# Four graph layers on eight cores: other PSUM units for the first head's tiles, and rho's small tile and the softmax sums moved up

## The chip, the cores and the metric

The kernel runs on one Trainium2 chip, on 8 cores, each with one graph of the batch of eight. The cores share nothing but the memory system; the program is the same on all. The metric is the device time of one execution, taken on the slowest core, in microseconds. Engines: TensorE (matmuls), VectorE, ScalarE, GpSimd, and SyncE, whose queue starts all transfers.

## The reference

Per graph x is 1024 x 128 and adj 1024 x 1024 (non-negative, mostly zero). Each layer starts with h = relu(layernorm(x)) and adds its result to x:

```python
x = x + mlp(h + adj @ h)                                   # L0: 128 -> 256 -> 128
x = x + relu(norm_adj @ h @ W.T + b)                       # L1: degree-normalised
x = x + attention(h, edge=adj, mask=adj)                   # L2: 8 heads of width 16
x = x + mean over 4 heads of elu(coefs_h @ fts_h + bias + h)   # L3
```

In L2 the scores of a head are `q k / 4 + W_e[h] * adj`, masked where adj is 0, then a softmax over the row. In L3

```python
coefs = alpha * softmax(leaky_relu(f1[n] + f2[m], 0.2) + mask) + (1 - alpha) * softmax(adj)
```

## The kernel before, in words

The nodes are cut into T = 8 tiles of 128. The program of each engine is written out by hand and engines meet at semaphores. PSUM is used as four units U[0] to U[3] of 128 x 1024 numbers. The list at lines 48 to 123 (`use(unit, key)`) assigns each result to a unit, in the order in which that unit is filled; `wait_free(key)` (line 325) lets TensorE wait until the earlier reader has given the unit back, `filled` and `wait_full` tell a reader that it is full, `freed` that it has been read. The unit of a tile therefore decides for which earlier reader TensorE waits.

**Head maxima (L2, from about 63 to 123 us).** The softmax needs a shift for each row and head. For each of the H = 8 heads TensorE makes eight row tiles of `q k` (lines 897 to 921), 128 x 1024 each. Tiles 0 and 1 (`DIRECT = 2`) are read by VectorE straight from PSUM (`direct_max`, line 1315), with the mask added on the way. To the other six TensorE adds the mask by a product with the identity (line 918); ScalarE copies them out as bf16 (line 628), and VectorE takes their maximum in six folds (`fold`, line 1301). The order of the tiles is `max_order(h)`: 0 2 1 3 4 5 6 7 in the first head, 0 2 3 4 1 5 6 7 in the others. The units come from `MAX_UNITS` (line 71): 2 1 2 1 for the first four tiles of the first head, then 0 3 2 1 over and over.

In the first head keys and queries are also split into bf16 parts. After its second and its fourth tile TensorE subtracts the part taken so far (`take_out`, line 870), from units 0 (keys) and 3 (queries); VectorE casts the key residual out of unit 0 (`k_bits`, line 1288), ScalarE the query residual out of unit 3 (`q_bits`, line 609). Units 0 and 3 are so held through these first tiles. VectorE's order there is: direct maximum of tile 0, cast 1, direct maximum of tile 1, cast 2, a reciprocal, the mask of tile 7, the first fold (lines 1332 to 1345). ScalarE's is: copy of tile 2, residual 1, copy of tile 3, residual 2, copies of tiles 4 to 7.

From h = 1 on VectorE's order in a head is: direct maximum of its first tile, two folds of the head before, direct maximum of tile 1, first fold of this head, three folds of the head before. After five heads it also makes the shifts of heads 0 to 3 (`shifts_of`, line 1323). After the sixth head (h = 5) TensorE turns them (`turn_shifts(0)`, line 889) into the result "maxT" 0, which lies on unit 2; ScalarE copies it out (`shift_row`, line 570) after the sixth head's tiles, and only then is unit 2 free for a tile of the next head.

**Scores (about 124 to 195 us).** Score tiles on units 0 and 1, mixed with the edge term by VectorE (line 1369), exponentiated by ScalarE, multiplied with the values by TensorE.

**Last layer (from about 210 us).** TensorE's queue (lines 1046 to 1078) interleaves `softmax_adj(j)` (line 1033: two halves of hN times exp(adj), summed over j on unit 2, the result "ca"), and `features(t)` (line 1042), with three small things in between: the transpose of the maxima of f2, their broadcast ("f2b"), and the transpose of rho. rho is exp(-0.8 f1x), 128 x 32 numbers; ScalarE makes it (line 689), VectorE clips it at 1 (line 1455), TensorE turns it (line 1072), ScalarE copies it out (line 692), SyncE writes it to memory (line 425) and reads each head's row back, broadcast to 128 partitions (line 430). `f1x` (line 1451) is what frees the result "f12", and `f2m` (line 1452) the result "f2b". ScalarE's order around it: exponentials of tiles (`exp_adj`), `penalty(0)`, `penalty(1)`, a column of ones, td and dj (lines 687, 688), rho, `penalty(2)`, the copy of the turned rho, the other penalties.

Then the four heads: for head h and tile j ScalarE scales rho (`scaled_rho`, line 696), VectorE makes the weights from it (line 1504), TensorE multiplies them with the values (`weigh`, line 1090; line 1091 in the profile), into units h % 2 and 2. In the first head ScalarE copies the sums "ca" from unit 2 (line 726) after its first scaled tile; TensorE's `base` products (line 1087), two ahead of the stream of `weigh` and two within, wait for this copy. `base(0)` lies on unit 3, `base(1)` on unit 1, which features 6 must have left; VectorE reads features 6 and 7 after its first weight tile (line 1497).

Of the kernel before, what the change touches and what calls it, by code (L numbers as in the profile page):

```python
# [11 lines left out]
ACT = mybir.ActivationFunctionType  # L12
# [7 lines left out]
LEAK = 0.2  # L20
# [4 lines left out]
def graph_layers(nc, x_in, adj_rows, adj_cols, small_in, early_in, late_in, turned_in, out, scratch, shifts, rho_row, sizes):  # L25

    _, T, D = x_in.shape
    N = T * P
    C1, H, H3 = sizes["hidden"] // P, sizes["heads"], sizes["gat_heads"]
# [20 lines left out]
    def use(unit, *key):  # L50
        uses[key] = (unit, count[unit])
        count[unit] += 1
# [15 lines left out]
    use(3, "q", 1)  # L68

    DIRECT = 2  # L70
    MAX_UNITS = [2, 1] + [[2, 1, 0, 3][n % 4] for n in range(H * T - 2)]

    def max_order(h):
        return [0, 2, 3, 4, 1, 5, 6, 7] if h else [0, 2, 1, 3, 4, 5, 6, 7]

    for h in range(H):
        for i, t in enumerate(max_order(h)):
            use(MAX_UNITS[h * T + i], "max", h, t)
            if (h, i) == (0, 3):
# [23 lines left out]
    EARLY = 2  # L103
# [25 lines left out]
    with ExitStack() as ctx:  # L129
        def sb(name, shape, dt=F32):  # L130
            return ctx.enter_context(nc.sbuf_tensor(name, shape, dt))

        def sem(name):
            return ctx.enter_context(nc.semaphore(name))

        U = [ctx.enter_context(nc.psum_tensor(f"U{i}", [P, N], F32)) for i in range(4)]
# [75 lines left out]
        caT = sb("caT", [P, N])  # L212
# [14 lines left out]
        f1x = sb("f1x", [P, T, H3])  # L227
        rhoN = sb("rhoN", [P, H3, T])
# [69 lines left out]
        tile_used = sem("tile_used")  # L298
        f2_part = sem("f2_part")
        rho_small = sem("rho_small")  # L300
# [19 lines left out]
        def wait_full(eng, *key):  # L320
            u, n = uses[key]
            eng.wait_ge(full[u], n + 1)
            return U[u]
# [6 lines left out]
        def wait_read(eng, *key):  # L330

            u, n = uses[key]
            eng.wait_ge(free[u], n + 2)
# [23 lines left out]
        def freed(ins, *key):  # L357
            return ins.then_inc(free[uses[key][0]], 1)

        def filled(ins, *key):  # L360
            return ins.then_inc(full[uses[key][0]], 1)
# [3 lines left out]
        W0 = T * H + T  # L365
# [156 lines left out]
        def _(act):  # L522
# [113 lines left out]
            for b, (j, g) in enumerate(BLOCKS[:-1]):  # L636
                for h4 in range(HG):
                    n = b * HG + h4
# [22 lines left out]
            def penalty(j):  # L661
                act.wait_ge(weights, E0 + j + 1)
                nc.scalar.activation(adjT[:, j, :], adjT[:, j, :], ACT.Exp, scale=PENALTY).then_inc(k_ready, 1)
# [19 lines left out]
            for j in range(EARLY):  # L683
                penalty(j)
            nc.scalar.activation(vals[:, :, :, P], one.unsqueeze(1).to_broadcast([P, T, H3]), ACT.Copy).then_inc(ones_col, 1)
            wait_read(act, "f2b")
            nc.scalar.activation(td[:, :, :], f2m[:, :, :], ACT.Exp)
            nc.scalar.activation(dj[:, :, :], f2m[:, :, :], ACT.Exp, scale=LEAK).then_inc(decays, 1)
            nc.scalar.activation(rhoN[:, :, :].rearrange("p h t -> p t h"), f1x[:, :, :], ACT.Exp, scale=-(1.0 - LEAK)).then_inc(rho_small, 1)
            penalty(EARLY)  # L690
            u = wait_full(act, "rho")
            freed(nc.scalar.activation(rho_rows, u[0:H3 * T, 0:P], ACT.Copy), "rho")
            for j in range(EARLY + 1, T):
                penalty(j)

            def scaled_rho(h, j):
# [15 lines left out]
            def scaled_sums(h):  # L712
# [6 lines left out]
                        freed(ins, "acc", h)  # L719
                ins.then_inc(scaled, 1)  # L720

            for h in range(H3):
                for j in range(T):
                    if (h, j) == (0, 1):
                        act.wait_ge(tile_used, W0)
                        freed(nc.scalar.activation(caT[:, :], U[2][:, :], ACT.Copy), "ca")
                    if h >= 2 and j == 3:
                        elu_exp(h - 2)
                    scaled_rho(h, j)
                if h:  # L730
                    scaled_sums(h - 1)
            h = H3 - 1
# [8 lines left out]
        def _(pe):  # L741
# [4 lines left out]
            def half(ap, i):  # L746
                return ap[:, i * HALF:(i + 1) * HALF]
# [100 lines left out]
            for k in range(2):  # L848
# [3 lines left out]
                for t in range(HT):  # L852
                    n = k * HT + t
# [88 lines left out]
            for b, (j, g) in enumerate(BLOCKS[:-1]):  # L942
                if j == 0:
                    pe.wait_ge(shift_in[g], 16)
                for h4 in range(HG):
                    h = HG * g + h4
# [86 lines left out]
            def softmax_adj(j):  # L1033
                u = wait_free("ca") if j == 0 else U[uses[("ca",)][0]]
                wait_normalised(pe, 3, j)
                pe.wait_ge(weights, E0 + j + 1)
                for k in range(NH):
                    last = pe.matmul(half(u, k), hN[:, j, :], half(ring[:, j, :], k), start=(j == 0), stop=(j == T - 1),  # L1038
                                     skip_group_check=True)
                last.then_inc(tile_used, 1)  # L1040

            def features(t):
                u = wait_free("fts", t)
                filled(pe.matmul(u[:, 0:H3 * P], hT[:, t * P:(t + 1) * P], fields["w3"], start=True, stop=True), "fts", t)  # L1044
# [21 lines left out]
            made("f2t")  # L1066
            filled(pe.matmul(u[:, 0:H3], f2top.to_broadcast([H3, P]), ident[0:H3, 0:H3], start=True, stop=True), "f2b")
            features(2)
            softmax_adj(5)
            u = wait_free("rho")  # L1070
            pe.wait_ge(rho_clipped, 1)
            filled(pe.transpose(u[0:H3 * T, 0:P], rhoN[:, :, :].rearrange("p h t -> p (h t)"), ident[:, :]), "rho")
            features(3)
            for j in range(6, T):
                softmax_adj(j)
# [511 lines left out]
```

## Time and profile before

| | us |
|---|---|
| median of 3 runs | 307.55 (307.31 to 307.65) |
| the profiled execution | 307.45 |
| its span on the slowest core (core 4) | 305.7 |
| spans of the eight cores | 303.2 to 305.7 |
| TensorE busy | 282.2 (92%) |
| VectorE busy | 254.7 (83%) |
| ScalarE busy | 225.8 (74%) |
| GpSimd busy | 128.9 (42%) |

All times in rows are microseconds from the start of the span. PE is TensorE, PEld its weight loads, DVE VectorE, ACT ScalarE, POOL GpSimd, SPq the queue of SyncE. An entry "x4" merges four instructions of one kind; in brackets stands how long the engine was idle before, and which instruction ended it. The ends of matmuls are modelled, so a matmul's stated end lies a little after the moment at which the next could start.

### The profile page before, as it was taken

The numbers are of one execution on the slowest core, as the hardware profiler recorded it, in microseconds if no ns is written. First come the engines' busy times: TensorE is split into PE (matmuls) and PEld (weight loads), VectorE is DVE, ScalarE is ACT, GpSimd is POOL, SyncE is SP. The second block draws the span as 40 slices with busy tenths as digits, with TensorE's granted clock in tenths as the row PEclk, the third lists the DMA queues.
The fourth block names the chain that finished last, engine by engine and source line by source line (L and its number), as shares of the span: only waits on it lengthen the run. The fifth ranks groups of instructions, "written<-read, shape, count | busy, mean of one in ns | idle before, by whom it ended". The sixth has DMA issues, their size and how long they took to land.

```text
span 305.7 us, 4410 instructions; the slowest of 8 cores (303.2 to 305.7 us)
## 1 busy us (share of the span) xinstructions
PE 282.2 (92%) x1604; PEld 158.4 (52%) x1604; DVE 254.7 (83%) x427; ACT 225.8 (74%) x277; POOL 128.9 (42%) x75
## 2 busy tenths in 40 slices
PE   7999999889999899788998999999998999999992
PEld 7456548534444346511111111157643879999992
DVE  2727899886999999999999999976344979999975
ACT  1766668667997896588888888977687766979612
POOL 1592499330000000799998889993940000000000
PEclk9999999999999999999999999999999999999998
DMA  6999600015799300000000000000004600000001
GB/s 161 342 302 340 225 0 3 0 25 211 112 131 132 41 3 0 3 3 0 0 2 1 0 0 2 1 0 2 0 2 101 175 0 2 1 2 2 0 2 70
DMA packets 7098, 18.34 MB, mean 60 GB/s; under 512 B 914, under 2 KB 1458, under 8 KB 7074
## 3 DMA queue, kind: packets, MB, share of 16 engines
q1 hardware_dynamic: 7076, 18.06, 24.0%
q8 instruction: 13, 0.21, 0.3%
q14 instruction: 9, 0.07, 0.1%
HBM read 15.70 MB, written 2.13 MB: 58 GB/s over the span
## 4 chain that ended last, share of the span: by engine, by line
PE 40%; DVE 40%; issue 10%; DMA 5%; ACT 2%; POOL 1%; SPq 1%; DVEq 0%; POOLq 0%; ACTq 0%
PE U L1091 18%; DVE ring L1369 10%; DVE ring L1312 7%; DVE U L1320 6%; DVE adjN L1369 5%; PE U L776 4%; PE U L1038 3%; DVE stat L1204 3%; DMA adjT<-adj_cols 3%; PE U L753 2%; PE U L1087 2%; DMA misc<-scratch_rho 2%; POOL stat L451 1%; PE U L913 1%; PE U L1044 1%
## 5 line engine op out<-in xcount | busy, mean ns | idle before, releaser
L1091 PEld LDWEIGHTS U<-stacks,ring 128*128 128x128 f32 x512 | 57.6, 192 | 1.4 <-issue 1.2
L1091 PE MATMUL U<-stacks,ring 128*128 128x129 f32 x512 | 57.7, 275 | 0.0
L470 POOL TENSOR_SCALAR m<-adjT 128x1024 f32<-128x1024 f32 x8 | 29.1, 3635 | 54.4 <-DVE mneg L1330 53.2
L531 ACT ACTIVATE ring<-U 128x1024 bf16<-128x1024 f32 x48 | 45.5, 1027 | 7.5 <-PE U L918 3.6
L1369 DVE SCALAR_TENSOR_TENSOR ring<-pm,col,U 128x1024 f32<-128x1024 f32 x40 | 48.3, 1274 | 0.1
L640 ACT ACTIVATE ring<-ring 128x1024 f32<-128x1024 f32 x40 | 42.3, 1057 | 6.2 <-DVE ring L1369 1.5
L753 PE MATMUL U<-stacks 97*128 97x512 bf16 x120 | 36.3, 384 | 8.3 <-DVE ring L1369 5.2
L913 PE MATMUL U<-adjN,misc 128*128 128x512 bf16 x128 | 35.5, 379 | 2.6 <-DVEq L1293 1.5
L1312 DVE TENSOR_TENSOR ring<-ring 128x1536 bf16<-128x1536 bf16 (+2 forms) x40 | 29.6, 755 | 1.9 <-ACT ring L531 1.3
L776 PE MATMUL U<-adjT,hN 128*128 128x512 f32 x64 | 30.0, 598 | 1.0 <-ACT hN L526 0.7
L753 PEld LDWEIGHTS U<-stacks 97*128 97x128 bf16 x120 | 6.8, 97 | 45.3 <-DVE ring L1369 29.2
L918 PE MATMUL U<-adjN,identB 128*128 128x512 bf16 x96 | 28.6, 379 | 0.0
L1369 DVE SCALAR_TENSOR_TENSOR adjN<-pm,col,U 128x1024 f32<-128x1024 f32 x20 | 24.3, 1273 | 0.0
L931 PE MATMUL U<-ring,va 128*32 128x512 f32 x176 | 23.4, 605 | 0.2 <-ACT ring L645 0.2
L640 ACT ACTIVATE adjN<-adjN 128x1024 f32<-128x1024 f32 x20 | 21.1, 1057 | 2.7 <-DVE adjN L1369 0.3
L913 PEld LDWEIGHTS U<-adjN,misc 128*128 128x128 bf16 x128 | 11.7, 98 | 19.6 <-DVE mx L1320 3.2
L799 PE MATMUL U<-ident 128*128 128x128 f32 x142 | 19.9, 295 | 1.6 <-POOL ident L444 1.6
L1504 DVE SCALAR_TENSOR_TENSOR ring<-stacks,td,adjT 128x1024 f32<-128x1024 f32 x16 | 19.8, 1276 | 1.4 <-ACT stacks L704 1.4
L475 POOL TENSOR_TENSOR pm<-m,adjT 128x1024 f32<-128x1024 f32 x8 | 19.0, 2378 | 3.9 <-DVEq L1359 3.5
L799 PEld LDWEIGHTS U<-ident 128*128 128x128 f32 x142 | 19.1, 211 | 2.2 <-POOL ident L444 1.6
L476 POOL TENSOR_TENSOR pm<-m,adjT 128x1024 f32<-128x1024 f32 x8 | 19.1, 2381 | 0.0
L508 POOL TENSOR_TENSOR adjT<-adjT,caT 128x1024 f32<-128x1024 f32 x8 | 18.7, 2387 | 0.1
(189 smaller groups left out, 458.1 us busy)
## 6 DMA issues: line engine op xcount, KB each, us to landing
adjT<-adj_cols SPq DMA_DIRECT2D x8, 512.0 KB, 10.7
adjN<-adj_rows SPq DMA_DIRECT2D x8, 512.0 KB, 17.8
stacks<-scratch_qk_parts SPq DMA_DIRECT2D x12, 256.0 KB, 13.7
scratch_qk_parts<-misc SPq DMA_DIRECT2D x2, 768.0 KB, 4.8
misc<-scratch_rho SPq DMA_DIRECT2D x3, 512.0 KB, 7.1
late_sb<-late SPq DMA_DIRECT2D x1, 900.0 KB, 19.9
xin<-x_tiles SPq DMA_DIRECT2D x2, 256.0 KB, 5.7
tmpT<-scratch_rho SPq DMA_DIRECT2D x1, 512.0 KB, 10.0
```

Source lines behind the costliest of these rows:

```text
L470: nc.gpsimd.tensor_scalar(m0[:, :], adjT[:, j, :], 0.0, MASKED, ALU.is_equal, ALU.mult).then_inc(m0_ready, 1)
L531: freed(nc.scalar.activation(dst, u[:, :], ACT.Copy), *key)
L640: nc.scalar.activation(score_tile(n), score_tile(n), ACT.Exp).then_inc(weights, 1)
L753: last = pe.matmul(half(u, i), lhsT, half(rhs, i), start=True, stop=True)
L776: last = pe.matmul(half(u, k), hN[:, m, :], half(adjT[:, m, :], k), start=(m == 0), stop=(m == T - 1 and k == 0), skip_group_check=True)
L799: pe.matmul(out, ident[:, :], ident[:, :], start=True, stop=True)
L913: last = pe.matmul(half(u, i), parts[:, 0, 0, t * P:(t + 1) * P], half(kh[h], i), start=True, stop=t < DIRECT)
L918: last = pe.matmul(half(u, i), identB[:, :], half(maskN[t], i), start=False, stop=True)
L931: last = pe.matmul(pv[32 * h4:32 * h4 + 32, k * HALF:(k + 1) * HALF], va[:, j, HG * g + h4, :], half(score_tile(b * HG + h4), k), start=(j ...
L1091: return pe.matmul(acc_of(h, t), ring[:, j, t * P:(t + 1) * P], vals[:, j, h, :], start=(j == 0 and t in (0, 3, 6)), stop=(j == T - 1), sk ...
L1312: ins = V.tensor_tensor(f[:, :, 0:width], f[:, :, 0:width], f[:, :, width:2 * width], ALU.max)
L1369: ins = V.scalar_tensor_tensor(score_tile(n), pm[:, bass.ds(sign[h] + (j % 2) * 2 * N, N)], wabs[:, h:h + 1], u[:, :], ALU.mult, ALU.add)
```

## The change

Four edits in three places. The list of units gives the first six tiles of the first head units 2 1 2 1 2 1, and from then on the cycle starts anew: 0 3 for its last two tiles, 2 1 0 3 2 1 0 3 for each later head (before: 0 3 2 1 0 3 2 1). ScalarE makes rho as soon as f1x is there, ahead of td and dj, and `penalty(2)` goes behind the copy of the turned rho. ScalarE copies the softmax sums ahead of the first scaled tile. TensorE turns rho ahead of `softmax_adj(5)` and no longer behind it. No instruction is added or left out.

```diff
-    MAX_UNITS = [2, 1] + [[2, 1, 0, 3][n % 4] for n in range(H * T - 2)]
+    MAX_UNITS = [2, 1, 2, 1] + [[2, 1, 0, 3][n % 4] for n in range(H * T - 4)]
...
             nc.scalar.activation(vals[:, :, :, P], one.unsqueeze(1).to_broadcast([P, T, H3]), ACT.Copy).then_inc(ones_col, 1)
+            wait_read(act, "f12")
+            nc.scalar.activation(rhoN[:, :, :].rearrange("p h t -> p t h"), f1x[:, :, :], ACT.Exp, scale=-(1.0 - LEAK)).then_inc(rho_small, 1)
             wait_read(act, "f2b")
             nc.scalar.activation(td[:, :, :], f2m[:, :, :], ACT.Exp)
             nc.scalar.activation(dj[:, :, :], f2m[:, :, :], ACT.Exp, scale=LEAK).then_inc(decays, 1)
-            nc.scalar.activation(rhoN[:, :, :].rearrange("p h t -> p t h"), f1x[:, :, :], ACT.Exp, scale=-(1.0 - LEAK)).then_inc(rho_small, 1)
-            penalty(EARLY)
             u = wait_full(act, "rho")
             freed(nc.scalar.activation(rho_rows, u[0:H3 * T, 0:P], ACT.Copy), "rho")
-            for j in range(EARLY + 1, T):
+            for j in range(EARLY, T):
                 penalty(j)
...
+            act.wait_ge(tile_used, W0)
+            freed(nc.scalar.activation(caT[:, :], U[2][:, :], ACT.Copy), "ca")
             for h in range(H3):
                 for j in range(T):
-                    if (h, j) == (0, 1):
-                        act.wait_ge(tile_used, W0)
-                        freed(nc.scalar.activation(caT[:, :], U[2][:, :], ACT.Copy), "ca")
                     if h >= 2 and j == 3:
                         elu_exp(h - 2)
                     scaled_rho(h, j)
...
             features(2)
-            softmax_adj(5)
             u = wait_free("rho")
             pe.wait_ge(rho_clipped, 1)
             filled(pe.transpose(u[0:H3 * T, 0:P], rhoN[:, :, :].rearrange("p h t -> p (h t)"), ident[:, :]), "rho")
+            softmax_adj(5)
             features(3)
```

## Rows read from the trace of the kernel before

**Rows 1.** Stretches of core 4: from:to, length, busy us by engine, clock, DMA, GB/s
```profile
79.86:86.33 6.47, 6.47 (x32) 2.94 (x30) 6.37 (x12) 5.81 (x7) 0.00 (x0) 1.00 1.09 133
...
251.60:298.70 47.10, 47.10 (x423) 47.09 (x422) 42.52 (x48) 31.57 (x48) 0.00 (x0) 1.00 0.01 2
298.70:305.70 7.00, 1.31 (x12) 1.12 (x11) 4.55 (x13) 1.26 (x3) 0.00 (x0) 0.79 0.21 76
```

**Rows 2.** The cores: span and granted clock
```profile
core 2: 305.0 us, clock 0.996
core 3: 305.2 us, clock 0.995
core 4: 305.7 us, clock 0.995
```

**Rows 3.** Timeline of core 4, first head: start, length, engine, line, operation
```profile
66.64 1.23 DVE L1320 CUSTOM_DVE_ANT_0 U<-U,adjN 128x1024 f32<-128x1024 f32 x1 [0.33 <-DVE misc L1291]
...
67.72 1.02 ACT L611 ACTIVATE misc<-U 128x1024 bf16<-128x1024 f32 x1
...
67.79 1.22 DVE L1291 CAST misc<-U 128x1024 bf16<-128x1024 f32 x1
69.12 0.60 PE L913 MATMUL U<-adjN,misc 128*128 128x512 bf16 x2 [1.50 <-DVEq L1293]
...
69.28 0.69 DVE L1269 TENSOR_SCALAR adjN<-adjN 128x1024 bf16<-128x1024 f32 x1
...
70.20 6.74 ACT L531 ACTIVATE ring<-U 128x1024 bf16<-128x1024 f32 x7 [1.46 <-PE U L918]
...
72.59 1.03 PE L913 MATMUL U<-adjN,misc 128*128 128x512 bf16 x4
73.37 1.23 DVE L1320 CUSTOM_DVE_ANT_0 U<-U,mask 128x1024 f32<-128x1024 f32 x1 [1.16 <-PE U L913]
```

**Rows 4.** Timeline of core 4, from the sixth head to the seventh
```profile
105.07 1.02 PE L913 MATMUL U<-adjN,misc 128*128 128x512 bf16 x4
105.56 0.26 ACT L572 ACTIVATE mrow<-U 32x128 bf16<-32x128 f32 x1
...
106.46 1.22 DVE L1320 CUSTOM_DVE_ANT_0 U<-U,mask 128x1024 f32<-128x1024 f32 x1
```

**Rows 5.** Timeline of core 4, last layer
```profile
223.88 0.19 DVE L1451 TENSOR_TENSOR f1x<-U,sm 128x32 f32<-128x32 f32 x1
...
224.54 1.88 PE L1038 MATMUL U<-ring,hN 128*128 128x512 f32 x4
...
224.58 0.24 ACT L689 ACTIVATE rhoN<-f1x 128x32 f32<-128x32 f32 x1
...
224.93 0.18 DVE L1455 TENSOR_SCALAR rhoN<-rhoN 128x32 f32<-128x32 f32 x1 [0.64 <-ACT rhoN L689]
...
226.26 0.27 PE L1072 MATMUL U<-ident,rhoN 128*32 128x128 f32 x1
...
231.52 2.93 PE L1044 MATMUL U<-late_sb,hT 128*128 128x512 f32 x6
...
233.42 1.15 ACT L704 ACTIVATE stacks<-misc,dj 128x1024 f32<-128x1024 f32 x1 [1.86 <-DMA misc<-scratch_rho]
...
234.48 1.00 ACT L726 ACTIVATE caT<-U 128x1024 f32<-128x1024 f32 x1
234.67 1.28 DVE L1504 SCALAR_TENSOR_TENSOR ring<-stacks,td,adjT 128x1024 f32<-128x1024 f32 x1 [1.40 <-ACT stacks L704]
...
235.74 3.67 PE L1087 MATMUL U<-m,caT 128*128 128x512 f32 x8 [1.28 <-ACT caT L726]
235.87 1.28 DVE L1437 TENSOR_TENSOR stacks<-U,small_sb 128x512 f32<-128x512 f32 x2
```

**Rows 6.** The base products in the timelines of cores 2 and 3
```profile
234.65 3.67 PE L1087 MATMUL U<-m,caT 128*128 128x512 f32 x8 [0.25 <-ACT caT L726]
...
235.27 3.67 PE L1087 MATMUL U<-m,caT 128*128 128x512 f32 x8 [0.41 <-ACT caT L726]
```

## The prediction

> **What bounds the kernel now.** I read the cores first, then the busy time by stretch, then the chain of waits, then the timeline at the two places which the diff touches. Core 4 ends last, at 305.7 us; cores 3 and 2 are 0.5 and 0.7 behind it and matter below [rows 2]. The stretches [rows 1] show two regimes. In one head of the head maxima (79.86 to 86.33) VectorE is busy 6.37 of 6.47 us: its own stream sets the pace, and what counts is when it begins and where it is held up. From 251.60 to 298.70 TensorE is busy all 47.10 us: there the end moves with the moment at which TensorE could begin its stream of row tiles. The chain of waits says the same: VectorE from the second head to the end of that phase, TensorE at the end, and between them the way of rho through a transpose, a copy, two transfers and a row tile to the copy of the softmax sums. So a wait taken away just ahead of either stream should reach the end; a wait beside it should not.
>
> **Part 1: units of the first head.** Now the fifth tile of the first head takes unit 0 and waits until VectorE has cast the second key residual out of it: the cast runs from 67.79 to 69.01, TensorE starts at 69.12 after 1.50 us idle [rows 3]. After the change it takes unit 2, whose reader is the direct maximum before that cast, 66.64 to 67.87. With the same 0.11 us from VectorE's end to TensorE's start it begins at 68.0, 1.12 earlier. What is late next? The four tiles come 0.87 us apart (69.12 to 72.59 is 3.47), so the third of them, now on unit 0, is due at 69.73, past the cast's end. The fourth, now on unit 3, is due at 70.6; ScalarE's query residual is out of it at 67.72 + 1.02 = 68.74. The mask of the last tile is ready at 69.28 + 0.69 = 69.97, before its mask product. ScalarE's copies go along (70.20 becomes 69.08), and the first direct maximum of the second head, for which VectorE waited 1.16 us, starts at 72.25 in place of 73.37 [rows 3]. From there VectorE is full. Gross gain 1.12 us; no instruction is added.
>
> The same list turns all later heads by two: from the second on each begins with unit 2 in place of 0. That is a renaming nearly everywhere, as each unit is still refilled four tiles later. After the sixth head (h = 5) it is not, and here part of the gain goes back. The transpose of the first four heads' shifts is laid on unit 2. Today the seventh head begins on unit 0 at once, 105.07; the copy of the turned shifts stands at the end of ScalarE's tile copies, 105.56 to 105.82 [rows 4], and unit 2 is wanted only at the third tile. After the change the seventh head begins on unit 2 itself, and TensorE waits for that copy: 105.82 + 0.11 = 105.93 on today's clock, 0.86 late. A direct tile needs 0.78 us from TensorE's start to VectorE's (72.59 to 73.37) [rows 3], so VectorE could start at 106.71 where it starts at 106.46 now [rows 4]: a hole of 0.25 us in the stream that sets the pace. The head's second direct tile is late by as much and no more (105.93 + 0.43 + 3 x 0.87 + 0.78 = 109.75, 3.04 behind the first, about what VectorE needs between the two anyway), and with 6 x 0.87 + 2 x 0.43 = 6.1 us of work per head against VectorE's 6.47 TensorE is ahead again in the eighth. Bounds: nothing lost, if the shift copy is shorter in effect than the tile copies ahead of it make it (the order allows little of that); 0.4, if the start after a ScalarE copy takes 0.26, as after the copy of the sums (235.48 to 235.74) [rows 5]. I take 0.25: here the unit is the last thing waited for ahead of the product, as at 69.12. Net of part 1: 1.12 - 0.25 = 0.87 us, on every core.
>
> At the end of the phase the first score tiles now follow tiles that ScalarE copies late, so they start up to 1.2 us later than the shift alone would have it. The price is nothing: VectorE, which reads them, still has all folds of the last head to do and is the cover; were it gone, that 1.2 would count.
>
> **Part 2: rho ahead of a softmax product.** f1x is made at 223.88 + 0.19 = 224.07, but rho's exponential starts at 224.58, behind two others [rows 5]. Ahead of them it can start at about 224.15: 0.43 earlier, 0.5 at most, 0.3 if the extra wait costs. The clip moves from 224.93 to 224.50 and ends, 0.18 later, at 224.68; transpose at 224.79. TensorE is free of the features before it at 224.54, where the product of tile 5 starts today, so it idles 0.25 us: that is the cost, and queued behind it are the products 5, 6 and 7, features 3 to 7 and the base products, all 0.25 later. The gain: the transpose runs 1.47 us earlier than at 226.26, and with it the copy (the exponential of penalty 2 no longer stands ahead of it), the issue on SyncE, which has nothing else queued, and both transfers. The first row of rho would be in by 233.42 - 1.47 = 231.95 [rows 5].
>
> **Part 3: the copy of the sums ahead of the first row tile.** Today ScalarE waits 1.86 us for rho, does the row tile at 233.42 and only then the copy, 234.48 to 235.48; TensorE, done with the features at 231.52 + 2.93 = 234.45, idles 1.28 us and starts the base products at 235.74 [rows 5]. The product of tile 7 ends at 231.68: four such matmuls take 1.88 with the modelled end, while the next instruction follows after 1.72 (224.54 to 226.26), a tail of 0.16, and features 5 follow it at 231.52. With the 0.25 it ends at 231.93. ScalarE's penalties, over at 233.42 - 1.86 = 231.56 today and no later then, are out of the way. So the copy runs to 232.97 in idle time, and TensorE no longer waits for it. But the first row tile now stands behind the copy: it starts at 232.9, not at the 231.95 at which rho is in. Only 0.5 of the 1.47 us is used; the rest is slack against a slow transfer. VectorE's first tile moves from 234.67 to 234.15.
>
> TensorE then runs from the last features straight into the base products: 234.45 - 0.16 + 0.25 = 234.54 in place of 235.74, 1.20 earlier on core 4. The second base product, 1.75 behind the first at 236.29, wants unit 1, which VectorE frees in features 6, behind its first tile: 235.87 - 0.5 + 0.69 = 236.06. Just in time, by 0.2. After that VectorE keeps up: TensorE's stream starts 3.50 behind the base products, at 238.04, and wants its third tile two tiles later (27 tiles are left at 251.60 and take 47.10 us, 1.74 each) at 241.5; VectorE has it at 234.15 + 3 x 1.28 + 1.28 for features 6 and 7 + some 1.4 for a base sum = 240.7.
>
> The metric is the slowest core, and this gain differs by core: it is the idle time ahead of the base products, plus 0.16, minus 0.25. Core 4: 1.28 idle, gain 1.19 (305.7 to 304.5) [rows 2, 5]. Core 3: 0.41 idle, gain 0.32 (305.2 to 304.9). Core 2: 0.25 idle, gain 0.16 (305.0 to 304.8) [rows 2, 6]. Cores 3 and 2 become the slowest, and the metric gains 305.7 - 304.9 = 0.8. Bounds: 0.3, if the cores that are last in other executions had as little idle time as core 3; 1.2, if they are all like core 4.
>
> **Sum.** 0.87 + 0.8 = 1.67 us. The profiled execution took 307.45 (a span of 305.7 and 1.75 around it), so 305.8; the median of the runs is 0.10 above it: 305.9. About 0.2%, some 0.6 us, is what a measurement of this kernel can tell from no change.
>
> **Rivals.**
> 1. *More reaches the end.* If the hole after the sixth head is covered (1.12 + 0.8), or cores with a long wait are last (0.87 + 1.2), it is 305.5 to 305.6; both together 305.2. For it: the idle time ahead of the base products runs from 0.25 to 1.28 by core [rows 5, 6]. Against: cores 2 and 3. Chance 0.12.
> 2. *Parts 2 and 3 give nothing on the last core*: the wait ahead of rho's transpose is 0.5 rather than 0.25, or the second base product waits for features 6, where 0.2 is all the slack. Then 0.87 stays: 306.7. Chance 0.12.
> 3. *Part 1 gives itself back wholly*, by holes like the one after the sixth head in other places: 307.55 - 0.8 = 306.75; with rival 2 no difference at all. Chance 0.06.
> 4. *Slower: TensorE's clock.* The stretches have a granted clock of 1.00, the 2.4 GHz level, but for the last, where TensorE is busy 1.31 of 7 us and the mean is 0.79, part of it at 1.2 GHz [rows 1]. The change opens a new idle place, up to 105.93, after the sixth head. Should the clock fall there, TensorE needs 12.2 us per head against VectorE's 6.47: of each microsecond at the low level 0.47 is lost, so from 3.6 us on the gain of 1.67 is gone, and one whole head costs 5.7: 311.6. Against it: 1.50 us idle at 69.12 [rows 3] left the clock at 1.00 in the stretch that follows, and that idle time gets shorter. Chance 0.04. The Trainium skill ("TensorE: Matmul & The Clock Gate", section "A second HAM failure mode: psum-queue depth-cycling") warns of this kind of loop: matmul groups that cycle through PSUM banks with short idles between them can make the clock swing. By that rule the kernel would be slower, and already the one before should swing; its rows show no swing.
>
> **How the numbers follow.** The forecast has 0.66, the rivals 0.12, 0.12, 0.06 and 0.04. Predicted is the forecast's 305.9. The bounds of the parts give 305.2 (1.12 + 1.2) and 306.5 (0.72 + 0.3); with rival 2 the range is 305.1 to 306.7, which holds some 0.85. Faster by over 0.2% takes the forecast, rivals 1 and 2 and part of 3: 0.88. Within 0.2%: 0.07. Slower: rival 4 and a little for what I don't see, 0.05.
>
> **What would show it.** In the profile after: no wait of TensorE on the residual cast at the first head's fifth tile; the first direct maximum of the second head 1.1 us earlier; TensorE waiting on the shift copy after the sixth head, and VectorE's next maximum held by 0.25. A wait of 0.25 ahead of rho's transpose; the copy of the sums ahead of the first row tile, and that tile waiting for no transfer; features and base products back to back on all cores. It would be wrong if the base products waited on VectorE, if the row tile still waited for rho, or if a granted clock under 1.00 stood in any stretch but the last.

## The result, and the profile after

| | before | changed |
|---|---|---|
| median of 20 runs | 307.58 us | 306.52 us |
| ratio | | 0.9964 (0.9956 to 0.9972) |
| single times up to 312 us | 307.25 to 308.27 | 305.79 to 307.88 |
| the profiled execution | 307.45 | 307.01 |
| its cores | 303.2 to 305.7 | 303.1 to 305.2 |

1.06 us are gained, where 1.67 were forecast. In rare executions of either kernel the cores of a die run at a much lower clock and the time is over 312 us; these are left out of all counts and means below. The single times tell something that the median hides: six of the twenty are at 306.04 or below, close to the forecast 305.9, but others lie up to two microseconds higher. The cores of the changed kernel, their span and granted clock:

```profile
core 0: 303.8 us, clock 0.999
core 1: 303.4 us, clock 0.998
core 2: 303.8 us, clock 0.999
core 3: 303.8 us, clock 0.998
core 4: 303.1 us, clock 0.994
core 5: 305.2 us, clock 0.991
core 6: 303.9 us, clock 0.994
core 7: 304.4 us, clock 0.991
```

Five cores stand within 0.5 us of each other at 303.4 to 303.9. Two have a mean clock of 0.991, and one of them, core 5, sets the time. So I read core 0 for what the edits did, and core 5 for what keeps the time up. Line numbers after the change are one lower than before from line 726 on. First core 0, first head (start, length, engine, line, operation), to be held against [rows 3]:

```profile
66.53 1.23 DVE L1319 CUSTOM_DVE_ANT_0 U<-U,adjN 128x1024 f32<-128x1024 f32 x1 [0.33 <-DVE misc L1290]
...
67.68 1.22 DVE L1290 CAST misc<-U 128x1024 bf16<-128x1024 f32 x1
67.88 0.61 PE L912 MATMUL U<-adjN,misc 128*128 128x512 bf16 x2 [0.36 <-DVE mx L1319]
...
72.12 1.23 DVE L1319 CUSTOM_DVE_ANT_0 U<-U,mask 128x1024 f32<-128x1024 f32 x1 [1.16 <-PE U L912]
```

TensorE now starts beside the cast instead of behind it: it idles 0.36 in place of 1.50 us. From the second direct maximum to the third it is 5.59 us, in [rows 3] 6.73: 1.14 gained. Then the same core from the sixth head to the seventh, against [rows 4]:

```profile
101.75 1.22 DVE L1319 CUSTOM_DVE_ANT_0 U<-U,adjN 128x1024 f32<-128x1024 f32 x1
...
103.18 0.27 PE L892 MATMUL U<-ident,mneg 128*32 128x128 f32 x1
104.31 0.26 ACT L572 ACTIVATE mrow<-U 32x128 bf16<-32x128 f32 x1
104.72 1.02 PE L912 MATMUL U<-adjN,misc 128*128 128x512 bf16 x4 [1.27 <-ACT mrow L572]
...
105.50 1.23 DVE L1319 CUSTOM_DVE_ANT_0 U<-U,mask 128x1024 f32<-128x1024 f32 x1 [0.21 <-PE U L912]
```

The foreseen wait is there: TensorE 1.27 us on ScalarE's copy of the shifts, VectorE 0.21 idle. The two direct maxima are 3.75 us apart, before 3.46: 0.29 goes back. In all, from the second direct maximum to the first mixing of scores it is 56.13 to 56.15 us on all eight cores, before 56.94 to 56.95: **0.81**. Core 0, last layer, against [rows 5]:

```profile
218.94 4.94 POOL L518 TENSOR_TENSOR pm<-late_sb,hN 128x512 f32<-128x512 f32 x4
...
222.66 1.13 PE L1043 MATMUL U<-late_sb,hT 128*128 128x512 f32 x2
...
222.96 0.19 DVE L1450 TENSOR_TENSOR f1x<-U,sm 128x32 f32<-128x32 f32 x1
...
223.20 0.25 ACT L687 ACTIVATE rhoN<-f1x 128x32 f32<-128x32 f32 x1
...
223.55 0.37 DVE L1454 TENSOR_SCALAR rhoN<-rhoN 128x32 f32<-128x32 f32 x1 [0.18 <-ACT rhoN L687]
...
224.07 0.27 PE L1070 MATMUL U<-ident,rhoN 128*32 128x128 f32 x1 [0.29 <-DVE rhoN L1454]
224.23 1.96 PE L1037 MATMUL U<-ring,hN 128*128 128x512 f32 x4
...
231.37 1.02 ACT L723 ACTIVATE caT<-U 128x1024 f32<-128x1024 f32 x1 [1.05 <-PE U L1037]
...
232.29 2.17 ACT L704 ACTIVATE stacks<-misc,dj 128x1024 f32<-128x1024 f32 x2
...
233.94 3.60 PE L1086 MATMUL U<-m,caT 128*128 128x512 f32 x8
```

The row tile waits for no transfer, and the base products for nothing. What is new to the forecast is the clip: 0.37 us, where it took 0.18 in [rows 5], so the transpose runs 1.11 after the start of f1x and not 0.91. All distances "from f1x" below are from its start. From f1x to the base products it is 10.93 to 10.98 us on all cores; before it was 10.41 to 11.94, as the transfer came. To the first weighing product the worst core had 15.44 before and has 14.41 now; the quickest had 13.84 and has 14.39, so it lost 0.55, which a metric of the slowest core does not see. Core 5 shows what is left, around the second shift transpose:

```profile
123.04 0.27 PE L892 MATMUL U<-ident,mneg 128*32 128x128 f32 x1 [0.56 <-issue]
...
124.30 0.61 PE L752 MATMUL U<-stacks 97*128 97x512 bf16 x2 [0.99 <-DVE ring L1368]
124.75 0.83 PE L798 MATMUL U<-ident 128*128 128x128 f32 x6
125.50 0.89 PE L752 MATMUL U<-stacks 97*128 97x512 bf16 x2
126.18 1.49 PE L798 MATMUL U<-ident 128*128 128x128 f32 x6
127.46 1.06 PE L752 MATMUL U<-stacks 97*128 97x512 bf16 x2
...
129.08 2.47 DVE L1368 SCALAR_TENSOR_TENSOR ring<-pm,col,U 128x1024 f32<-128x1024 f32 x2 [1.26 <-PE U L752]
```

The stretches of the same core (columns as in [rows 1]):

```profile
120.00:125.00 5.00, 3.45 (x29) 2.94 (x28) 4.77 (x9) 2.01 (x3) 1.83 (x1) 1.00 0.01 2
125.00:130.00 5.00, 5.00 (x26) 4.07 (x25) 3.74 (x4) 3.51 (x4) 4.92 (x3) 0.66 0.01 3
130.00:135.00 5.00, 4.73 (x30) 1.22 (x28) 5.00 (x5) 4.13 (x4) 4.82 (x2) 1.00 0.01 3
```

Six records of identity matmuls that take 0.83 us at 124.75 take 1.49 at 126.18: the clock has gone from 2.4 to 1.2 GHz, and the mean of the stretch is 0.66. VectorE, which sets the pace, then waits 1.26 us for a score tile. From the first mixing to f1x cores 5 and 7 need 101.48 us, the others 100.29 to 100.43: **the fall costs 1.2**. Ahead of it TensorE idled 0.56 us, turned the shifts and idled again, for 0.99 us, until 124.30.

### The profile page after: what moved, and what is told of

The parts are those of the page before. It is cut to its first block, busy times and chain, and to the rows that moved or that the text cites. A ratio compares the mean times of both kernels' runs of the same rounds, so it can differ in the third digit from the quotient of the medians.

```text
span 305.2 us, 4410 instructions; the slowest of 8 cores (303.1 to 305.2 us)
## 1 busy us (share of the span) xinstructions
PE 283.4 (93%) x1604; PEld 160.2 (52%) x1604; DVE 255.0 (84%) x427; ACT 225.9 (74%) x277; POOL 128.8 (42%) x75
## 4 chain that ended last, share of the span: by engine, by line
PE 43%; DVE 39%; issue 9%; ACT 4%; DMA 2%; POOL 1%; DVEq 0%; ACTq 0%; POOLq 0%
PE U L1090 18%; DVE ring L1368 10%; DVE ring L1311 7%; DVE U L1319 6%; DVE adjN L1368 5%; PE U L775 5%; PE U L1037 4%; PE U L752 3%; DVE stat L1203 3%; PE U L1086 2%; DMA xin<-x_tiles 2%; PE U L912 2%; PE U L1043 1%; PE U L798 1%; ACT ring L659 1%
## 5 line engine op out<-in xcount | busy, mean ns | idle before, releaser
L798 PE MATMUL U<-ident 128*128 128x128 f32 x142 | 21.1, 307 | 1.6 <-POOL ident L444 1.6
L798 PEld LDWEIGHTS U<-ident 128*128 128x128 f32 x142 | 20.6, 224 | 2.5 <-POOL ident L444 1.6
L451 POOL TENSOR_TENSOR stat<-stat,col 128x2 f32<-128x2 f32 (+1 forms) x11 | 9.8, 889 | 22.4 <-DVE stat L1142 22.4
```

What stands on the lines that cost most here:

```text
L798: pe.matmul(out, ident[:, :], ident[:, :], start=True, stop=True)
```

## The experiments

For every execution the clock and the span of each core are known, also for the kernel before that ran beside the variants. I call a core low when its mean clock is 0.992 or less; in every profiled execution that had such a core, its low stretch was the one between 120 and 130 us. The mean can miss a fall: core 5 in the profile of e5_shift_unit0 has one and a mean of 0.994. The counts are therefore lower bounds. "Others" are the spans of the cores that are not low.

| kernel | median, us | ratio to before | low cores | others: mean, mean of each execution's slowest |
|---|---|---|---|---|
| before, beside the runs | 307.93 to 308.00 | 1 | 65 of 608 | 304.8 to 305.0, 305.8 to 305.9 |
| changed, first series | 306.52 | 0.9964 (0.9956 to 0.9972) | 16 of 160 | 303.8, 304.3 |
| changed_again | 306.53 | 0.9953 (0.9933 to 0.9972) | 7 of 96 | 303.9, 304.4 |
| e1_units | 306.94 | 0.9968 (0.9956 to 0.9980) | 1 of 56 | 304.0, 305.1 |
| e2_last_layer | 307.44 | 0.9979 (0.9967 to 0.9991) | 7 of 80 | 304.7, 305.2 |
| e3_shift_unit | 306.54 | 0.9958 (0.9943 to 0.9973) | 4 of 48 | 304.1, 304.8 |
| e4_fill | 307.07 | 0.9969 (0.9953 to 0.9985) | 0 of 72 | 304.3, 305.3 |
| e5_shift_unit0 | 306.99 | 0.9961 (0.9942 to 0.9981) | 33 of 88 | 303.7, 304.4 |
| e6_clip_alone | 306.72 | 0.9956 (0.9936 to 0.9977) | 7 of 88 | 304.0, 304.6 |
| e7_fill_five | 306.30 | 0.9941 (0.9915 to 0.9966) | 0 of 64 | 303.9, 304.5 |
| e8_before_fill | 307.59 | 0.9984 (0.9959 to 1.0009) | 0 of 96 | 304.9, 305.9 |
| e9_unit0_fill | 305.98 | 0.9923 (0.9898 to 0.9949) | 0 of 88 | 303.7, 304.3 |
| e10_transpose_back | 306.88 | 0.9956 (0.9929 to 0.9983) | 7 of 88 | 304.1, 304.7 |

**The parts alone.** The units by themselves, in the kernel before:

```diff
-    MAX_UNITS = [2, 1] + [[2, 1, 0, 3][n % 4] for n in range(H * T - 2)]
+    MAX_UNITS = [2, 1, 2, 1] + [[2, 1, 0, 3][n % 4] for n in range(H * T - 4)]
```

> Only the list of units is changed, the last layer is as before. Theory A (the gain of the units is 0.87 us, and something in it brings the fall of TensorE's clock just after the second shift transpose, which cores 5 and 7 of the changed kernel show, to 0.5 for 3.4 us): the first direct maximum of the second head 1.1 us earlier, the one after the sixth head held 0.25, 306.7 us where no core falls, and in a good part of the executions a core 1.3 us longer with a clock of 0.991, so single times spread from 306.6 to 308. Theory B (the fall comes from the changes in the last layer, or is the chip's and not the kernel's): times within 0.4 us of each other around 306.7, no core with a low clock near 125 us; if it is the chip's, the runs of the kernel before show as many low cores.

From the second direct maximum to the first mixing the eight cores need 56.13 to 56.14, as in the changed kernel: 0.81 is the units' own. From f1x to the first weighing product they spread from 13.91 to 14.93, by the transfer. One low core of 56: fewer than the theory had, and the spread of the times came from the transfers. The ratio is worth 0.98 us, more than the 0.81, as the kernel before beside it had its usual falls (they add 0.27 us to the mean of its slowest core, 306.19 against 305.92) and this run had almost none.

The last layer by itself is the changed kernel with the old list:

```diff
-    MAX_UNITS = [2, 1, 2, 1] + [[2, 1, 0, 3][n % 4] for n in range(H * T - 4)]
+    MAX_UNITS = [2, 1] + [[2, 1, 0, 3][n % 4] for n in range(H * T - 2)]
```

> Only rho and the copy of the sums are moved, the units are as before. Theory A: no core with a clock of 0.991, single times within 0.4 us of each other. The gain by the recorded working was 0.8 us (306.75); with the longer clip seen after the change (0.37 instead of 0.18 us, so that features and base products come 0.57 late instead of 0.25) it is 0.5: 307.05. Theory B: executions with a low core at 125 us as in the changed kernel, times spread up to 308.

The head maxima take 56.95 as before, f1x to the weighing 14.37 to 14.42 on all cores. But 7 of 80 cores are low, with the units as before: Theory A, that the fall comes with the units, is wrong. The kernel before then showed the same beside these runs, 17 of 176. The gain of this part, 0.9979, is 0.65 us; the forecast had 0.8.

**The changed kernel again,** unaltered:

> The changed kernel itself, on the same chip as the three variants of it and with the granted clock of every core of every execution of the kernel before beside it. Theory A (the two gains are 0.81 us in the head maxima and on average some 0.6 in the slowest core's last layer, and each core of either kernel has a chance near one in ten of a fall of the clock near 125 us, worth 1.2 us): low cores as frequent in both kernels, 6 to 12 in 100; the cores of the changed kernel lie closer together than those of the kernel before, so a low core is the slowest more often; ratio 0.995 to 0.997. Theory B (the change brings the fall): low cores in the changed kernel at least three times as frequent as before.

Low cores in the changed kernel are 23 of 256 over both series, in the kernel before 65 of 608 over three: 9 and 11 in 100. The fall belongs to both. In this series the slowest of the other cores went from 305.89 to 304.36, 1.53 us, close to the forecast; with low cores in, the slowest went from 306.15 to 304.82, 1.33.

**The hole after the sixth head.** Two attempts to give the shift transpose another unit:

```diff
-            use(2, "maxT", 0)
+            use(3, "maxT", 0)
```

> The changed kernel, with the transpose of the first four heads' shifts on unit 3 instead of unit 2. If the hole of 0.25 us after the sixth head is the wait for its copy, the direct maxima there are 6.46 us apart as in the other heads, and an execution without a fall of the clock takes 305.65 us instead of 305.9. If the hole has another cause, it stays at 0.25 to 0.3 and the time at 305.9. If the fall of the clock near 125 us hangs on this idle time, it is gone as well and no time is over 306.2; if it hangs on what stands around the second shift transpose, low cores stay as frequent as in the changed kernel.

The two direct maxima stayed 3.77 us apart. I had overlooked that unit 3 is the one that the sixth head's last tile takes: TensorE waits in order for its copy ahead of the transpose. From core 0 of that run:

```profile
105.42 0.27 PE L892 MATMUL U<-ident,mneg 128*32 128x128 f32 x1 [1.31 <-ACT ring L531]
...
106.35 1.23 DVE L1319 CUSTOM_DVE_ANT_0 U<-U,mask 128x1024 f32<-128x1024 f32 x1 [0.23 <-PE U L912]
```

The wait of 1.31 us is only moved ahead of the transpose. Unit 0 has neither fault:

```diff
-            use(2, "maxT", 0)
+            use(0, "maxT", 0)
```

> The changed kernel, with the transpose of the first four heads' shifts on unit 0, which the seventh head wants only for its third tile, as the kernel before had it with unit 2. If the hole after the sixth head is the wait for the unit of its first tile, the two direct maxima there are 3.46 us apart again instead of 3.75 and the way from the second direct maximum of the first head to the first mixing shrinks from 56.13 to 55.84; on unit 3 it did not, since the unit was given back by the sixth head's last copy and TensorE waited there in order. If the hole stays at 3.75 the cause is another.

Core 0:

```profile
103.92 0.27 PE L892 MATMUL U<-ident,mneg 128*32 128x128 f32 x1 [0.39 <-ACT ring L531]
104.08 1.02 PE L912 MATMUL U<-adjN,misc 128*128 128x512 bf16 x4
104.57 0.26 ACT L572 ACTIVATE mrow<-U 32x128 bf16<-32x128 f32 x1
...
105.46 1.22 DVE L1319 CUSTOM_DVE_ANT_0 U<-U,mask 128x1024 f32<-128x1024 f32 x1
```

The next head starts ahead of the copy of the shifts, the hole is gone (3.46), and the way to the first mixing is 55.80 to 55.83. The cause is shown, and the price of the hole is 0.31. Yet the kernel is no faster: 33 of 88 cores are low. One thing around the second shift transpose is not as in the other kernels. TensorE now comes to it earlier against VectorE, which makes the shifts, and idles 0.97 to 0.98 us ahead of it on all eight cores; in every other profiled kernel so far it is 0.55 to 0.57. The 0.99 behind it is the same. Core 4, one of four on which the clock fell in that profile:

```profile
122.74 0.27 PE L892 MATMUL U<-ident,mneg 128*32 128x128 f32 x1 [0.97 <-issue]
```

**The low cores.** `keep_clock(n)` multiplies the identity by itself n times, into a place that nothing reads; both kernels have such matmuls at other places. Here they go right behind the second shift transpose, eight at first:

```diff
                         turn_shifts(1)
+                        keep_clock(8, U[3][:, HALF:HALF + P])
```

> The changed kernel, with eight more matmuls of the identity right behind the second shift transpose (0.9 us in TensorE's idle 1.26 us there, on a part of unit 3 that nothing reads). If low activity around that transpose lets the clock fall, no core shows 0.991 any more, the single times lie within 0.4 us of 305.9 and the median with them. If the fall comes from elsewhere, the spread from 305.8 to 307.9 stays and the median stays near 306.5. If the added matmuls delay the next score product, the mixing of VectorE is late by some 0.1 us.

No low core of 72, but the kernel is slower than the changed one without a fall: the eight take 1.78 us and not the 0.9 expected, as each is recorded as two matmuls of 0.11 us. TensorE has only 1.26 there, and from the first mixing to f1x it is 100.66 instead of 100.30. With five:

> The changed kernel, with five matmuls of the identity (1.1 us) in place of eight behind the second shift transpose. Eight took 1.78 us, more than the 1.26 that TensorE idles there, and cost 0.36 us on the way from the first mixing to f1x (100.66 instead of 100.30), but none of 72 cores had a low clock. Five should end before the unit comes free: 100.30 again, no or hardly any core with 0.991, single times 305.7 to 306.4, median 306.1. If the fall does not hang on TensorE's activity there, 6 to 12 in 100 cores stay low.

```profile
122.03 0.27 PE L892 MATMUL U<-ident,mneg 128*32 128x128 f32 x1 [0.56 <-issue]
122.14 1.28 PE L798 MATMUL U<-ident 128*128 128x128 f32 x10
123.29 0.61 PE L752 MATMUL U<-stacks 97*128 97x512 bf16 x2
```

On core 0 the score product starts 1.26 us after the transpose, as without them, the way is 100.29 to 100.39 on all cores, and none of 64 is low. The same in the kernel before:

> The kernel before, with only the five matmuls behind the second shift transpose. So far the kernel before had 39 low cores of 400 and the changed kernel 23 of 256: the fall belongs to both. Theory: the five matmuls take it away here too (none or one core in 100 low), but the slowest core hardly gains, since without a fall its time is set by the core with the latest rho (spread of the cores 0.9 us against 0.4 in the changed kernel): ratio to the kernel before 0.998 to 1.000. If the falls were what sets the kernel before, the gain would be near 0.5 us or more: 0.998 and below.

None of 96 low, and beside it 26 of 208 of the kernel before without them. Its ratio of 0.9984 (0.9959 to 1.0009) can't be told from 1, and so does not decide between the theory and its rival, a gain near 0.5: the median is 0.41 lower, and the mean of the slowest core 0.48 (306.39 to 305.91). Without the low cores the slowest is the same, 305.84 and 305.91. Both remedies in the changed kernel:

```diff
-            use(2, "maxT", 0)
+            use(0, "maxT", 0)
...
                         turn_shifts(1)
+                        keep_clock(5, U[3][:, HALF:HALF + P])
```

> The changed kernel with both remedies: shifts of the first four heads on unit 0 (hole of 0.29 us gone, but 33 of 88 cores low) and five matmuls behind the second shift transpose (no low core of 64). If the remedies add: from the second direct maximum to the first mixing 55.82 us, no low core, median 0.3 under that of the changed kernel with the five matmuls alone (306.3): 306.0, ratio 0.993 to 0.994. If the more frequent falls with unit 0 have another cause than idle time behind the second shift transpose, low cores stay above 10 in 100 and the median near 306.9.

None of 88 low, 55.80 to 55.82 to the first mixing, 305.98 us, 0.9923: the version that beats both kernels; from e7_fill_five its interval does not part it. TensorE still idles 0.97 to 0.98 us ahead of the transpose here, and no clock falls: the frequent falls with unit 0 needed the idle time behind it as well. That they were frequent there goes with the longer idle time ahead: 0.97 and 0.99 us give at least 33 low cores of 88, 0.56 and 0.99 about one in ten. No run changes the first of the two alone, so this is not shown apart from the 0.3 us by which the phase is earlier.

**The clip.** td and dj behind the copy of the turned rho:

```diff
             nc.scalar.activation(rhoN[:, :, :].rearrange("p h t -> p t h"), f1x[:, :, :], ACT.Exp, scale=-(1.0 - LEAK)).then_inc(rho_small, 1)
-            wait_read(act, "f2b")
-            nc.scalar.activation(td[:, :, :], f2m[:, :, :], ACT.Exp)
-            nc.scalar.activation(dj[:, :, :], f2m[:, :, :], ACT.Exp, scale=LEAK).then_inc(decays, 1)
             u = wait_full(act, "rho")
             freed(nc.scalar.activation(rho_rows, u[0:H3 * T, 0:P], ACT.Copy), "rho")
+            wait_read(act, "f2b")
+            nc.scalar.activation(td[:, :, :], f2m[:, :, :], ACT.Exp)
+            nc.scalar.activation(dj[:, :, :], f2m[:, :, :], ACT.Exp, scale=LEAK).then_inc(decays, 1)
```

> The changed kernel, with ScalarE's td and dj behind the copy of the turned rho. VectorE's clip of rho takes 0.18 us in the kernel before and 0.37 in the changed one. Theory: it is slowed by the two small exponentials that ScalarE runs at the same time; then it takes 0.18 here, the transpose comes 0.2 earlier, and from f1x to the base products it is 10.76 instead of 10.96 us. Rival: the clip is slow because it starts right behind the exponential that it waits for, whatever else runs; then it stays 0.37 and the way stays 10.96.

My theory fell. Core 0 of that run:

```profile
220.75 3.72 POOL L518 TENSOR_TENSOR pm<-late_sb,hN 128x512 f32<-128x512 f32 x3
...
223.78 0.25 ACT L687 ACTIVATE rhoN<-f1x 128x32 f32<-128x32 f32 x1
224.13 0.38 DVE L1454 TENSOR_SCALAR rhoN<-rhoN 128x32 f32<-128x32 f32 x1 [0.18 <-ACT rhoN L687]
...
224.66 0.27 PE L1070 MATMUL U<-ident,rhoN 128*32 128x128 f32 x1 [0.29 <-DVE rhoN L1454]
...
224.97 0.27 ACT L689 ACTIVATE mrow<-U 32x128 f32<-32x128 f32 x1 [0.94 <-PE U L1070]
```

ScalarE is idle beside the clip, and it takes 0.38 all the same. Nor is it TensorE's idling: in the next run TensorE multiplies beside it and the clip takes 0.37 to 0.39. The traces point to GpSimd, whose product `pm<-late_sb,hN` stands in the rows: here it ends at 220.75 + 3.72 = 224.47, the clip at 224.51. On all 80 cores of the ten profiled executions with the early rho the clip begins 0.31 to 0.36 us ahead of the end of that product, takes 0.35 to 0.40 and ends 0.03 to 0.05 behind it. On all 24 cores of the three with the old order it begins 0.09 to 0.14 behind the product's end and takes 0.18; core 6 of the kernel before:

```profile
217.74 6.19 POOL L518 TENSOR_TENSOR pm<-late_sb,hN 128x512 f32<-128x512 f32 x5
...
224.04 0.18 DVE L1455 TENSOR_SCALAR rhoN<-rhoN 128x32 f32<-128x32 f32 x1 [0.64 <-ACT rhoN L689]
```

The rival that the expectation names, that the clip is slow because it starts right behind its exponential, falls too: it starts 0.11 us behind it in the kernel before (224.82 to 224.93) and 0.10 in this run. That the early clip waits for GpSimd fits every core; no run moves GpSimd's product, so it is read from the traces and not tested.

**The transpose back** behind the softmax product of tile 5, all else as changed:

```diff
             features(2)
+            softmax_adj(5)
             u = wait_free("rho")
             pe.wait_ge(rho_clipped, 1)
             filled(pe.transpose(u[0:H3 * T, 0:P], rhoN[:, :, :].rearrange("p h t -> p (h t)"), ident[:, :]), "rho")
-            softmax_adj(5)
```

> The changed kernel, with only the transpose of rho put back behind the softmax product of tile 5. The wait of 0.45 us ahead of it goes; rho is turned 2.35 us after f1x as in the kernel before, its rows land 1.2 us later than in the changed kernel. By the theory the base products start at f1x + 10.4 on every core instead of 10.96, but on cores with a late transfer the second base product then waits for features 6: from f1x to the first weighing product 13.85 us on a quick core, 14.4 to 14.6 on a slow one, against 14.40 on all cores of the changed kernel. The slowest core then gains nothing, and the cores spread wider again: median as the changed kernel's within 0.3 us. If the early transpose is only a loss, the kernel is 0.5 faster than the changed one: 306.0.

The base products start at f1x + 10.40 to 10.41 on all cores. Then the second waits; core 6:

```profile
234.58 1.88 PE L1086 MATMUL U<-m,caT 128*128 128x512 f32 x4
234.84 1.28 DVE L1503 SCALAR_TENSOR_TENSOR ring<-stacks,td,adjT 128x1024 f32<-128x1024 f32 x1 [1.28 <-ACT stacks L704]
...
236.78 1.98 PE L1086 MATMUL U<-m,caT 128*128 128x512 f32 x4 [0.33 <-DVE stacks L1436]
```

From f1x to the weighing it is 14.43 to 14.44 on six cores and 14.54 and 14.68 on two with a later transfer, against 14.36 to 14.41 in the changed kernel. The quick core's 13.85 that I expected does not exist: the copy of the sums now stands ahead of the first tile on every core, so VectorE's first tile and with it features 6 come late on all. The early transpose thus pays 0.05 on most cores and up to 0.3 on a slow one, not 1.47; nearly the whole gain of the last layer is the copy of the sums ahead of the first tile. This run, too, bears on the time only within its noise (306.88).

## Why the prediction was right or wrong, point by point

*Which stream sets the pace:* right. 0.81 us taken out ahead of VectorE's stream and the wait ahead of TensorE's both reach the end of an undisturbed core.

*Part 1:* forecast 1.12 - 0.25 = 0.87, measured 1.14 - 0.29 less a remainder of 0.04, 0.81. The hole after the sixth head, which the diff does not show, was where it was foreseen, with its cause (e5_shift_unit0).

*Part 2:* the step that failed is "the clip moves from 224.93 to 224.50 and ends, 0.18 later". It takes 0.37, so TensorE waits about 0.45 instead of 0.25. Bringing rho 0.43 us forward put its clip beside GpSimd's product, which in the kernel before had just ended; the sum took the clip's 0.18 along unchanged and did not ask what runs at the new time. Behind the clip everything is later: from f1x to the base products 10.96 in place of the 10.66 that the sum had (224.07 less the 0.19 of f1x, to 234.54). The term was too small by 0.3, of which the clip is 0.2. The other 0.1 is the price of breaking TensorE's stream, which the sum took as nothing: from the transpose to the next instruction it is 0.16 us (224.07 to 224.23) against 0.11 in its old place, and the product of tile 5 behind it takes 1.79 (224.23 to 226.02) against 1.72. The gain called 1.47 was rightly not counted in full, but the slack it was to buy is worth little (e10_transpose_back).

*Part 3:* right in mechanism: no core waits for the copy of the sums or for rho. The second base product was said to come just in time, by 0.2, and does on all cores of the profile after. e4_fill has the case in which it does not. On its core 3 the first of the two transfers ended 2 us later than on the other cores, TensorE idled 0.85 us for features 6, and that core was the slowest at 305.9:

```profile
234.49 2.19 ACT L704 ACTIVATE stacks<-misc,dj 128x1024 f32<-128x1024 f32 x2 [1.09 <-DMA misc<-scratch_rho]
...
237.68 1.98 PE L1087 MATMUL U<-m,caT 128*128 128x512 f32 x4 [0.85 <-DVE stacks L1437]
```

*The slowest core:* forecast gain 1.67, measured 1.06, and 1.40 in changed_again's series (307.93 to 306.53). Two things separate the changed kernel from the forecast 305.9. The first is the 0.3 of part 2. From f1x to the first weighing product core 4 gained 0.97 (15.36 to 14.39) where the forecast had 1.19, core 3 0.12 (14.48 to 14.36) where it had 0.32, and core 2 lost 0.05 instead of gaining 0.16. Core 3, which the forecast had last, then ends at 305.2 - 0.81 - 0.12 = 304.3 and not at 304.0, and 304.28 is what the slowest core that is not low has in the mean of the twenty executions. The second is the fall of the clock, which the sum had nowhere: with the low cores the same mean is 304.74, 0.46 more. Of the twenty executions, seven had no low core and a median of 305.94, thirteen had one or two and 306.83. That the seven lie so near the forecast is in part luck, as the 0.3 is missing from it.

The kernel before has the falls too, at 0.3 to 0.6 us in the mean of the slowest core (306.15 against 305.89, 306.39 against 305.84), so only a part of their price shows as a smaller gain: in changed_again's series it is 1.53 without low cores and 1.33 with them. Why the first series has 1.06 and the second 1.40 stays open: the changed kernel has the same median in both (306.52, 306.53), and for the kernel before in the first series the cores are known for the profiled execution alone.

*Rival 4, the clock:* the prediction had the fall after the sixth head, and the kernel slower by it. It did not come there, and no profile has it there. But the clock was not as steady as the one profiled execution of before made it seem: the fall is behind the second shift transpose, in both kernels, on one core in ten, and 1.2 us long. That only the last stretch was under 1.00 was true of eight cores of one execution, too few to see the fall. The sign that the prediction names, a clock under 1.00 in a stretch other than the last, did appear, on cores 5 and 7. The Trainium skill's section on psum-queue depth-cycling in "TensorE: Matmul & The Clock Gate" speaks of short idles between groups of matmuls. In the head maxima, where the units do cycle with short idles, no profiled execution shows a fall. The same page's section "HAM oscillation — how this bites in real kernels" puts the loss on waits that leave TensorE without work, there of about 3 to 5 us for a transfer. With that the runs agree in kind, as 320 cores with matmuls in that idle time had no low one (72, 64, 96 and 88), against 65 of 608 without; in size they do not, as idle times of 0.56 and 0.99 us were enough here.

*Rivals 1 to 3:* the hole was not covered, and the last layer gave more than nothing. Rival 2's first condition came nearly true, a wait of 0.45 ahead of rho's transpose where it named 0.5, but it did not take the whole gain of parts 2 and 3 with it: 0.65 was left (e2_last_layer). Its second mechanism exists, but on a core with a late transfer only. Its 306.7 is nearer to the measured 306.52 than the forecast's 305.9 is, which is luck: most of the distance is the clock.

## What to carry to other kernels

Ask of a renamed buffer not only who gives it back at the place of the edit, but who else lies on that list: a rotation by two moved a small transpose from the third tile's unit onto the first one's and cost 0.29 of 1.14 us. A small result belongs on a buffer that is free by then and is not the next one wanted. When a small operation is moved forward, look at what every other engine runs at its new time, as its old duration may belong to its old neighbours. With eight cores the time is a maximum: a profile of one execution shows neither a disturbance that meets one core in ten nor how the cores' waits are spread, so list the clock and the span of every core over many executions. Once the spread by transfers was gone, the rare fall of the clock set the time, and five idle-time matmuls, fitted into the gap, took it away.

## What I had not expected of the hardware

TensorE's clock falls to 1.2 GHz behind two idle times of 0.56 and 0.99 us with one small transpose between, but only on about one core in ten, whichever kernel; where the first of the two was 0.97 us, on 33 of 88. A clip of 128 x 32 numbers on VectorE took 0.18 us behind a product of GpSimd's and 0.35 to 0.40 beside its end, on every core, with ScalarE busy or idle, TensorE busy or idle; it never ended before that product did. And a transfer of 16 KB that took 2 us from the transpose to the next issue on all other cores took 4.1 on one (225.11 to 229.20, e4_fill).
